# The second norm's rows by a transpose and a ScalarE copy, and the choice of expert in five VectorE steps

## What was changed

TensorE transposes `h2T` back, in a PSUM bank of its own (`h2_ps`), and ScalarE copies it into `rows`. GpSimd's multiplication and addition, `h2_part`, `modB` and its broadcast DMA of 128 KB in each turn go away; GpSimd still writes the token numbers. To free the bank, q's projection goes into the fourth quarter of the two banks of k, v and u, as two matmuls, ahead of the second of k, v, u, and ScalarE reads it before the tanh. The expert's number is no longer found by MAX8 and FIND_INDEX8, but by a maximum over 8 logits, a difference, a score (the expert's rank where the difference is 0), the best score, and a comparison with it, each of both halves of the batch at once. The rows of `mod` in HBM shrink to the two gates, and the tiles' PSUM banks move.

```diff
@@ -196,10 +195,10 @@
         gatedT = sb("gatedT", [P, PAIR, SEQ])
         x2_sb = sb("x2_sb", [P, RING, T, D])
         xn2 = sb("xn2", [P, PAIR, T, D])
-        h2_part = sb("h2_part", [P, T, D])
         h2T = sb("h2T", [P, PAIR, SEQ])
-        top8 = sb("top8", [P, RING, T, EXPERTS])
-        top_no = sb("top_no", [P, RING, T, EXPERTS], U32)
+        top = sb("top", [P, T])
+        score = sb("score", [P, T, EXPERTS])
+        best = sb("best", [P, T])
         onehot = sb("onehot", [P, RING, T, EXPERTS], BF16)
         logit_d = sb("logit_d", [P, RING, T, EXPERTS])
         probs = sb("probs", [P, RING, T, EXPERTS])
@@ -247,7 +246,8 @@
         xnT_ps = ps[:, 0, 0:SEQ]
         xn2T_ps = ps[:, 4, SEQ:2 * SEQ]
         kvu_ps = ps[:, 1:3, 0:3 * D]
-        qT_ps = ps[:, 3, 0:SEQ]
+        qT_ps = ps[:, 1:3, 3 * D:4 * D]
+        h2_ps = ps[:, 3, 0:SEQ]
         gatedT_ps = ps[:, 4, 0:SEQ]
         att_ps = ps[:, 5, 0:SEQ]
         kv_ps = ps[:, 5, SEQ:SEQ + D]
@@ -259,11 +259,11 @@
         cT_ps = ps[:, 4, 0:BATCHES]
         modT_ps = ps[:, 2, 0:4 * BATCHES].rearrange("p (j b) -> p j b", j=4)
         b1T_ps = ps[:, 7, 0:EXPERTS * CH]
-        mod_rows_ps = ps[0:BATCHES, 6, :].rearrange("b (j d) -> b j d", j=4)
+        mod_rows_ps = ps[0:BATCHES, 6, 0:2 * D].rearrange("b (j d) -> b j d", j=2)
 
         hid_ps = ps[:, 0:PAIR, :]
-        tT_ps = ps[:, 3, 0:P]
-        y_ps = ps[:, 2::3, 0:D]
+        tT_ps = ps[:, 5, 0:P]
+        y_ps = ps[:, 2:4, 0:D]
 
 
         c_loaded, wmod_loaded, w_loaded = sem("c_loaded"), sem("wmod_loaded"), sem("w_loaded")
@@ -354,16 +353,13 @@
                     b, s = t.b(5), t.slot(5)
                     sp.wait_ge(x2_done, b + 1)
                     sp.dma_start(out_b[bass.ds(b, 1)].rearrange("o p t d -> p (o t) d"), x2_sb[:, s, :, :]).then_inc(x2_stored[s], 16)
-                    if not (isinstance(b, int) and b < RING):
-                        sp.wait_ge(h2_done, b - RING + 1)
-                    sp.dma_start(modB[:, s:s + 1, :], mod_dram[bass.ds(b, 1), D:3 * D].partition_broadcast(P)).then_inc(mod_spread[s], 16)
                 if t.live(6):
 
                     b, s = t.b(6), t.slot(6)
                     if not (isinstance(b, int) and b < RING):
                         sp.wait_ge(scattered[s], 16 * (T * t.lap(6) + 1))
                     sp.dma_start(rows[:, s, :, ROW_G:ROW_G + D],
-                                 mod_dram[bass.ds(b, 1), 3 * D:4 * D].partition_broadcast(P).to_broadcast([P, T, D])
+                                 mod_dram[bass.ds(b, 1), D:2 * D].partition_broadcast(P).to_broadcast([P, T, D])
                                  ).then_inc(gate_put[s], 16)
                     if t.loop is not None:
                         load_expert(t.b(8))
@@ -426,7 +421,7 @@
             nc.gpsimd.affine_select(out=upto[:, :, :], in_=upto[:, :, :], compare_op=ALU.is_ge, fill=0.0, base=0,
                                     pattern=[[1, EXPERTS], [-1, EXPERTS]], channel_multiplier=0).then_inc(consts, 1)
             nc.gpsimd.memset(ones[:, :], 1.0)
-            nc.gpsimd.iota(expert_no[:, :], [[1, EXPERTS]], base=0, channel_multiplier=0,
+            nc.gpsimd.iota(rank_down[:, :], [[-1, EXPERTS]], base=EXPERTS, channel_multiplier=0,
                            allow_small_or_imprecise_dtypes=True).then_inc(consts, 1)
             nc.gpsimd.iota(region[:, :], [[TOKENS, EXPERTS]], base=0, channel_multiplier=0,
                            allow_small_or_imprecise_dtypes=True)
@@ -499,23 +494,15 @@
                     if isinstance(b, int) and b == 0:
                         for slot in range(RING):
                             pool.wait_ge(scattered[slot], 16)
-                    pool.wait_ge(mod_spread[s], 16 * (t.lap(7) + 1))
-                    pool.wait_ge(xn2_done, 2 * b + 2)
-                    if not (isinstance(b, int) and b == 0):
-                        pool.wait_ge(h2_done, b)
-                    nc.gpsimd.tensor_tensor(h2_part[:, :, :], xn2[:, s % PAIR, :, :],
-                                            modB[:, s:s + 1, D:2 * D].to_broadcast([P, T, D]), ALU.mult).then_inc(h2_step, 1)
                     if not (isinstance(b, int) and b < RING):
                         pool.wait_ge(scattered[s], 16 * (T * t.lap(7) + 1))
                     nc.gpsimd.tensor_copy(rows[:, s, :, ROW_TOK:ROW_TOK + 1].rearrange("p t o -> p (t o)"),
-                                          token_no[:, bass.ds(b, 1), :].rearrange("p o t -> p (o t)"))
-                    pool.wait_ge(h2_step, b + 2)
-                    nc.gpsimd.tensor_tensor(rows[:, s, :, ROW_H:ROW_H + D], h2_part[:, :, :],
-                                            modB[:, s:s + 1, 0:D].to_broadcast([P, T, D]), ALU.add).then_inc(h2_done, 1)
+                                          token_no[:, bass.ds(b, 1), :].rearrange("p o t -> p (o t)")).then_inc(token_put, 1)
                 if t.live(8):
 
                     b, s = t.b(8), t.slot(8)
                     pool.wait_ge(h2_done, b + 1)
+                    pool.wait_ge(token_put, b + 1)
                     pool.wait_ge(gate_put[s], 16 * (t.lap(8) + 1))
                     wait_apart(pool, row_no_done, b + 1, pool_passed)
                     for n in range(T):
@@ -586,9 +573,8 @@
                     sc.wait_ge(kvu_ready, b + 1)
                     nc.scalar.activation(k_sb[:, s % PAIR, :, :], kvu_ps[:, :, 0:D], ACT.Relu).then_inc(k_done, 1)
                     nc.scalar.activation(v_sb[:, s % PAIR, :, :], kvu_ps[:, :, D:2 * D], ACT.Copy).then_inc(v_done, 1)
+                    nc.scalar.activation(qT[:, s % PAIR, :].rearrange("p (n k) -> p n k", n=T), qT_ps, ACT.Relu).then_inc(qT_done, 1)
                     nc.scalar.activation(tanh_u[:, s % PAIR, :, :], kvu_ps[:, :, 2 * D:3 * D], ACT.Tanh, scale=0.5).then_inc(tanh_done, 1)
-                    sc.wait_ge(qT_ready, b + 1)
-                    nc.scalar.activation(qT[:, s % PAIR, :], qT_ps, ACT.Relu).then_inc(qT_done, 1)
                 if t.live(5):
                     b, s = t.b(5), t.slot(5)
                     sc.wait_ge(gatedT_ready, b + 1)
@@ -600,8 +586,6 @@
                                          bias=modT[:, 0, bass.ds(b, 1)]).then_inc(hT_done, 1)
                 if t.live(7):
                     b, s = t.b(7), t.slot(7)
-                    if not (isinstance(b, int) and b < PAIR):
-                        sc.wait_ge(h2_step, b - PAIR + 2)
                     for n in range(T):
                         nc.scalar.activation(xn2[:, s % PAIR, n, :], x2_sb[:, s, n, :], ACT.Identity,
                                              scale=inv[:, ip, LN2_LO + n:LN2_LO + n + 1],
@@ -615,6 +599,10 @@
                     b, s = t.b(8), t.slot(8)
                     sc.wait_ge(logit_d_done, b + 1)
                     nc.scalar.activation(probs[:, s, :, :], logit_d[:, s, :, :], ACT.Exp).then_inc(probs_done, 1)
+                    sc.wait_ge(h2_ready, b + 1)
+                    if not (isinstance(b, int) and b < RING):
+                        sc.wait_ge(scattered[s], 16 * (T * t.lap(8) + 1))
+                    nc.scalar.activation(rows[:, s, :, ROW_H:ROW_H + D], h2_ps.rearrange("p (t d) -> p t d", t=T), ACT.Copy).then_inc(h2_done, 1)
                 if t.live(5):
                     b, s = t.b(5), t.slot(5)
                     sc.wait_ge(proj_ready, b + 1)
@@ -771,9 +759,7 @@
                 if t.live(8):
 
                     wait_apart(dve, logit_ready, b8 + 1, dve_passed)
-                    for n in range(T):
-                        top = nc.vector.max(top8[:, s8, n, :], logit_ps[:, n, :])
-                    top.then_inc(top_step, 1)
+                    nc.vector.tensor_reduce(top[:, :], logit_ps, AX.X, ALU.max).then_inc(top_step, 1)
                 root(0)
                 if at(t, PLAN_TURN):
                     plan_early(0)
@@ -781,11 +767,16 @@
                 if at(t, PLAN_TURN):
                     plan_early(1)
                 if t.live(8):
-                    wait_apart(dve, top_step, 2 * b8 + 1, dve_passed)
-                    for n in range(T):
-                        top = nc.vector.max_index(top_no[:, s8, n, :], top8[:, s8, n, :], logit_ps[:, n, :])
-                    top.then_inc(top_step, 1)
+                    dve.wait_ge(top_step, 3 * b8 + 1)
+                    nc.vector.tensor_tensor(logit_d[:, s8, :, :], logit_ps, top[:, :].unsqueeze(2).to_broadcast([P, T, EXPERTS]),
+                                            ALU.subtract).then_inc(logit_d_done, 1)
                 root(2)
+                if t.live(8):
+
+                    dve.wait_ge(logit_d_done, b8 + 1)
+                    nc.vector.scalar_tensor_tensor(out=score[:, :, :], in0=logit_d[:, s8, :, :], scalar=0.0,
+                                                   in1=rank_down[:, :].unsqueeze(1).to_broadcast([P, T, EXPERTS]),
+                                                   op0=ALU.is_ge, op1=ALU.mult).then_inc(top_step, 1)
                 if at(t, PLAN_TURN):
```

(46 more changed lines are left out.)

## The program it belongs to

```python
h = _layernorm(x) * (1 + ca) + sa
q, k, v, u = relu(h @ Wq.T) / scale, relu(h @ Wk.T), h @ Wv.T, silu(h @ Wu.T)   # 16 heads of 8
kv = einsum('bhlk,bhlv->bhkv', k, v)
out = srms_norm(einsum('bhlk,bhkv->bhlv', q, kv)) * u
x = x + ga * (out @ Wo.T)
h = _layernorm(x) * (1 + cb) + sb
logits = h @ gate_w
probs = softmax(logits); expert = argmax(probs); w = probs[expert]
y = gelu(h @ w1[expert] + b1[expert]) @ w2[expert] + b2[expert]
x = x + gb * w * y
```

## The kernel as it stood

| what | value |
|---|---|
| time, median of 3 runs | 221.93 us (221.5 to 224.15) |
| the profiled execution's own time | 222.52 us |
| its span | 220.0 us |
| busy: TensorE, VectorE, ScalarE, GpSimd | 179.8, 148.5, 138.9, 142.4 us |
| one turn with all steps live (the `gain` of one turn at 76.18, of the next at 82.25 us) | 6.07 us |
| first GELU tile's matmuls (`up`) on TensorE begin | 127.5 us |

### Profiler output for the unedited kernel

One profiled execution on the slowest core, in us unless ns is written; L12 is line 12 of the kernel. 1 busy time (PEld: TensorE's weight loads), 2 busy tenths in 40 slices (PEclk: granted clock), 3 DMA queues, 4 the chain that ended last, 5 costly groups with the idle time before them and its releaser, 6 DMA issues.

```text
span 220.0 us, 6238 instructions
## 1 busy us (share of the span) xinstructions
PE 179.8 (82%) x1279; PEld 153.3 (70%) x1280; DVE 148.5 (68%) x812; ACT 138.9 (63%) x445; POOL 142.4 (65%) x172
## 2 busy tenths in 40 slices
PE   0988968988898888888763499999999999999900
PEld 0544646766676666677652399999999999999800
DVE  1686899899999999999999737664344434444300
ACT  2337667877788888986636457756656756766500
POOL 7212743457676666777784857888778768777850
PEclk9999999999999999999755559999999999999995
DMA  5516993228936988785766673457765646533200
GB/s 164 164 36 131 296 162 75 70 81 196 200 104 207 212 226 192 171 228 115 118 134 132 193 194 99 40 85 137 139 133 91 94 88 104 63 28 26 22 1 0
DMA packets 32872, 27.24 MB, mean 124 GB/s; under 512 B 4232, under 2 KB 30400, under 8 KB 32848
## 3 DMA queue, kind: packets, MB, share of 16 engines
q1 hardware_dynamic: 25088, 19.45, 38.9%
q0 software_dynamic: 7472, 7.39, 18.0%
q10 hardware_dynamic: 288, 0.13, 0.2%
HBM read 17.44 MB, written 9.97 MB: 125 GB/s over the span
## 4 chain that ended last, share of the span: by engine, by line
PE 42%; DVE 32%; issue 13%; POOL 3%; ACT 2%; DMA 2%; DVEq 2%; SPq 0%; POOLq 0%
PE ps L1039 17%; PE ps L1050 15%; PE ps L1026 2%; DVE top_no L786 2%; DMA wmod_sb<-in_L_wmod_dram 2%; DVE err L734 2%; DVE shift L860 2%; POOL out_dram L478 2%; DVE mean_var L877 1%; DVE st L807 1%; DVE silu_u L795 1%; DVE guess L732 1%; DVE err L737 1%; DVE st L863 1%; DVE mean_var L823 1%
## 5 line engine op out<-in xcount | busy, mean ns | idle before, releaser
L478 POOL DMA_INDIRECT out_dram<-res,dst_no x39 | 61.6, 1579 | 15.5 <-issue 12.0
L563 ACT ACTIVATE actT<-ps,b1T 128x128 f32<-128x128 f32 x156 | 44.7, 367 | 26.2 <-PE ps L1039 25.7
L1039 PE MATMUL ps<-tT,w_tile 128*128 128x128 f32 x312 | 43.3, 284 | 0.4 <-DVE w_tile L935 0.3
L1050 PE MATMUL ps<-w_sb,actT 128*128 x312 | 42.2, 278 | 0.5 <-DVE res L945 0.5
L522 POOL DMA_INDIRECT row_table<-rows,row_no x32 | 31.9, 998 | 15.4 <-DVE row_no L867 5.2
L1039 PEld LDWEIGHTS ps<-tT,w_tile 128*128 128x128 f32 x312 | 39.7, 200 | 1.1 <-issue 0.7
L1050 PEld LDWEIGHTS ps<-w_sb,actT 128*128 128x128 f32 x312 | 38.2, 193 | 1.0 <-issue 0.7
L488 POOL TENSOR_TENSOR gain<-silu_u,inv 128x256 f32<-128x256 f32 x16 | 10.0, 627 | 26.3 <-DVE inv L746 26.3
L935 DVE COPY w_tile<-w_sb 128x512 f32 x36 | 15.8, 438 | 16.4 <-issue 14.5
L943 DVE TENSOR_TENSOR dst_no<-got,skip 128x1 uint32<-128x1 f32 x39 | 6.2, 160 | 25.0 <-PE ps L1052 20.5
L581 ACT ACTIVATE xn<-x_sb,shift,inv 128x128 f32<-128x128 f32 (+1 forms) x32 | 14.0, 488 | 6.4 <-DVE shift L860 6.3
(11 more groups left out here) (179 smaller groups left out, 426.5 us busy)
## 6 DMA issues: line engine op xcount, KB each, us to landing
got<-row_table SPq DMA_DIRECT2D x39, 129.0 KB, 2.3
w_sb<-in_L_ffn_w_dram SPq DMA_DIRECT2D x16, 256.0 KB
out_dram<-x_sb SPq DMA_DIRECT2D x16, 128.0 KB, 4.3
modB<-mod_rows SPq DMA_DIRECT2D x16, 128.0 KB, 4.7
rows<-mod_rows SPq DMA_DIRECT2D x16, 128.0 KB, 5.9
row_table<-got POOLq DMA_DIRECT2D x4, 258.0 KB, 6.9
gateB<-mod_rows SPq DMA_DIRECT2D x4, 256.0 KB, 6.2
x_sb<-in_L_attn_x_dram SPq DMA_DIRECT2D x1, 1024.0 KB, 12.0
```

What stands on the lines that cost most here:

```text
L478: nc.gpsimd.indirect_dma_start(out=out_rows, out_offset=bass.IndirectOffsetOnAxis(ap=dst_no[:, s:s + 1], axis=0), in_=res[:, s, :], in_off ...
L563: last = nc.scalar.activation(actT[:, s, ch * P:(ch + 1) * P], hid_ps[:, k % PAIR, ch * P:(ch + 1) * P], ACT.Gelu, bias=b1T[:, bass.ds(e * ...
L1039: last = nc.tensor.matmul(hid_ps[:, k % PAIR, ch * P:(ch + 1) * P], w1_tile[:, s, ch * P:(ch + 1) * P], tT[:, s, :], start=True, stop=True)
L1050: nc.tensor.matmul(y, actT[:, s, ch * P:(ch + 1) * P], w2_sb[:, bass.ds(e * FF + ch * D, D)], start=(ch == 0), stop=False)
```

## Expected

The prediction took VectorE to bound the kernel while all stages are live. Turns 0.6 us shorter, over 11 or 12 turns, give 7 us, with the last turns cancelling out: 221.9 - 7 = 215.0 us, range 210.5 to 219.5.

## On the chip

The edit saved 2.8% of the run time.

| what | before | after |
|---|---|---|
| median of the runs | 222.08 us | 215.69 us |
| lowest and highest of four runs | 221.5, 224.15 us | 215.04, 218.04 us |
| ratio to before | 1 | 0.9716 (95% interval 0.9658 to 0.9775) |
| profiled execution, its span | 222.52, 220.0 us | 215.30, 213.5 us |
| mean of 8 turns with all or nearly all steps live | 6.00 us | 5.27 us |

`gain` is the GpSimd operation by whose starts the turns are measured, `up` the first matmuls of an expert tile. The 8 turns go from the sixth `gain` to the fourteenth (51.72 to 99.69 us before, 49.80 to 91.95 after). By the timeline the first `up` begins at 127.28 us before and at 120.90 after; the last four rows of the table are from the two profiled executions. The kernel became 6.4 us faster. Twelve of the 15 turns got shorter, by 0.73 us on the mean, which is 8.8 us.

What follows compares the result with a forecast made beforehand.

Steps and rivals of the forecast that it cites:

- The cause: In full-load turns two GpSimd operations compete with VectorE over SBUF; without them shift loses 0.25 us, gated 0.45.
- The choice of expert: On VectorE, five short steps replacing MAX8 and FIND_INDEX8 with their loads should save another 0.15 us a turn.
- What sets the new turn: ScalarE's copy and TensorE's transposes add about 0.3 us each; both engines need about 5.4 us; turns of 5.5 us.
- the spare time read from busy shares: Per turn with all stages live: VectorE about 0.25 us to spare, TensorE 0.75, ScalarE 1.05.
- The last turns: Behind full load, at TensorE's half clock: longer choosing and transposes cost about 1 us, missing competition returns as much.
- The sum: Over the whole kernel: 11 or 12 turns, each 0.6 us shorter, give 7 us; 221.9 - 7 = 215 us.
- The rival: In full-load turns TensorE and ScalarE bound at once; turns shrink 0.1 us only; 222.5 us; chance of within 2% 0.2.

## Afterwards

### Why the prediction was right, and which terms were off

**The cause.** The prediction said that in a turn with all steps live VectorE sets the pace, and that two GpSimd operations on SBUF beside it lengthen two of its operations. That is the main cause of the measured 6.4 us (222.08 to 215.69), and it is shown. After the change `gated` took 408 ns instead of 874 and `shift` 175 ns instead of 411 (means of 55 to 105 us), which is 0.70 us a turn, as forecast. With two GpSimd operations on scratch tiles put back beside VectorE, with no one waiting for them and no broadcast, `gated` took 874 ns again, the turn 5.81 us instead of 5.27 and the kernel 220.04 us instead of 215.69. With the rows made by transposes and a ScalarE copy alone, and the old choice of expert, the kernel took 215.79 us: all of the gain. That it is the access to SBUF is read from the rows: `bn_stats`, a VectorE operation with one input from SBUF, kept its 0.28 us inside the same GpSimd operation that held up `shift`, which has two.

**The choice of expert.** It was put at 0.15 us a turn. Alone in the kernel before it took the turn from 6.00 to 5.79 us and the kernel to 219.45 us, so it is worth 0.2 us a turn while VectorE sets the pace. Together with the new rows it adds nothing that can be measured (215.69 against 215.79 us), because VectorE then no longer sets it.

**What sets the new turn.** The prediction let ScalarE's copy and TensorE's transposes both add their length, 0.3 us each, said that both engines then need about 5.4 us, and expected turns of 5.5 us, 0.6 less. This term was mis-sized: the mean turn went from 6.00 to 5.27 us, 0.73 less. By its own figures TensorE would even have needed 5.6 us (6.07 - 0.75 + 0.3), and the kernel ran below that, so the spare time read from busy shares was not the spare time there was. Neither addition costs its length. Doubling the two transposes left the mean turn at 5.28 us, and doubling the copy made it 5.32, though the profile of the changed kernel has TensorE busy for 34.92 and ScalarE for 34.40 of 35 us. In each turn before the change ScalarE had waited for TensorE's transposes of `xn2` (0.73 us of idle time), and the copy was put into just this wait; 0.20 us of waiting are left. What remains is a loop of ScalarE's order with this one wait in it. That this loop is the bound is read from the timelines and agrees with both doublings; no run took it apart.

**The last turns.** They were put at plus 1 and minus 1 us, so at nothing. They cost 2.55 us: from the last `gain` (the GpSimd operation that marks a turn) to the first tile's matmuls went 17.04 us before and 19.59 after. TensorE stood still for 6.5 us until the first fetch of table rows landed; before the change it didn't wait for this fetch. It had been issued behind a broadcast of 128 KB. Issued ahead of it, it landed in 2.54 us instead of 6.69, and the kernel took 211.75 us. This is the step of the sum that failed: the prediction looked at what VectorE and TensorE do there and not at the DMA queue. The kernel before had the same order of issues and no fetch over 3.8 us; why the changed one took 6.69 is open.

**The sum.** 8.8 us were won in the turns where 7 were forecast (twelve turns by 0.73 us, not 11 or 12 by 0.6), 2.55 us were lost behind them where nothing was, hence 6.4 us measured (215.69) against 7 forecast (215.0). Two terms were off by 1.8 and 2.55 us in opposite directions, so it is partly luck that the total came out within 0.7 us.

**The rival.** It said that TensorE and ScalarE become the bound at once, in a ring through all engines, and leave 0.1 us a turn. Its size did not come: 0.73 us a turn arrived. That VectorE stopped being the bound, and that a loop through ScalarE and TensorE seems to have taken its place, is in its sense.

### What to carry to other kernels

Look for VectorE operations that take much longer than their size says, and for a GpSimd operation on SBUF that ends when they end; here it paid 6.4 us to move that work to TensorE and ScalarE, although they were busier than GpSimd. Put added work where its engine already waits: here one more copy of 0.27 us made the turn 0.05 us longer, because it filled a wait. And when a stage gets faster, look at what the next one fetches, and behind what that fetch stands in its queue.

### What the runs showed that was not expected

- A busy share near 100% did not mean a full engine. ScalarE's copies of 256 columns start 0.27 us apart, but the row of one and the same copy, into `x2`, lasts 0.36 us in the kernel before, 0.43 in the kernel after and 0.51 with one copy more ahead of it. In these three kernels the row was the longer the fewer waits ScalarE had, and the longer rows covered the wait of 0.20 us. The spacing of the starts was the measure that held.
- Beside GpSimd's operation a small VectorE operation lasted to its end and did not merely go slower: an operation of 4 columns took 0.41 us (0.14 alone) and ended within 0.01 us of GpSimd's.
- A change of the order of two DMA issues, with no work removed, was worth 4 us (211.75 against 215.69 us), nearly two thirds of what the whole change had brought.
